# Five nodes to a run of 128 edge slots in the count tiles of a graph network

**Profile.** How to read it: one execution, slowest core, us unless ns; L and a number is a source line. 1 busy time by engine, 2 the same in 40 slices (tenths; PEclk the granted TensorE clock), 3 DMA queues, 4 the chain that set the end, 5 groups by cost and what they waited for, 6 DMA issues and landing times.

```text
span 4462.9 us, 66610 instructions
## 1 busy us (share of the span) xinstructions
PE 3021.2 (68%) x26545; PEld 2771.2 (62%) x26545; DVE 1930.8 (43%) x4856; ACT 795.8 (18%) x1708; POOL 1887.0 (42%) x1911
## 2 busy tenths in 40 slices
PE   1376666666766677737777777777857777777777
PEld 1265556666666566636667666666846766666667
DVE  9476667777777677742233332323301111111112
ACT  5122222222222223332111111111100000000000
POOL 6654444454454452033443344444144444444441
PEclk9987888888887788857787888887868878877788
DMA  4334333343434343343333333233453333333334
GB/s 118 84 101 110 98 100 112 97 116 101 115 100 114 96 116 104 111 125 120 113 100 113 113 112 130 88 129 115 149 127 127 112 122 118 113 124 113 112 128 124
DMA packets 341546, 504.30 MB, mean 113 GB/s; under 512 B 278786, under 2 KB 284344, under 8 KB 316401
## 3 DMA queue, kind: packets, MB, share of 16 engines
q1 hardware_dynamic: 280102, 402.60, 27.6%
q0 software_dynamic: 60512, 94.12, 9.8%
q10 hardware_dynamic: 616, 3.20, 0.3%
HBM read 362.65 MB, written 137.13 MB: 112 GB/s over the span
## 4 chain that ended last, share of the span: by engine, by line
PE 51%; another core or an unknown queue 16%; DVE 14%; issue 14%; ACT 2%; DVEq 1%; DMA 1%; SPq 0%; POOL 0%; ACTq 0%; POOLq 0%
PE psum L1105 34%; PE psum L1085 6%; DVE arena L958 4%; PE psum L1127 3%; PE psum L1120 3%; DVE arena L984 2%; DVE arena L955 2%; DVE arena L968 1%; PE psum L1068 1%; DVEq L1017 1%; ACT arena L1205 1%; PE psum L1140 1%; PE psum L1190 1%; PE psum L1186 1%
## 5 line engine op out<-in xcount | busy, mean ns | idle before, releaser
L1266 POOL DMA_INDIRECT arena<-table,srcT x1840 | 1799.8, 978 | 2248.8 <-PE psum L1127 1626.5
L1105 PE MATMUL psum<-arena 125*125 125x193 bf16 (+1 forms) x19200 | 2378.8, 274 | 385.6 <-issue 335.6
L1105 PEld LDWEIGHTS psum<-arena 125*125 125x125 fp8e4 x19200 | 2112.3, 157 | 491.6 <-issue 448.9
L1085 PE MATMUL psum<-arena 128*125 128x200 f16 x2272 | 609.4, 287 | 573.7 <-issue 290.0
L958 DVE TENSOR_SCALAR arena<-iota,keyT,oddT 128x200 f16<-128x200 f16 x2272 | 697.5, 335 | 601.3 <-remote 326.7
L1205 ACT CAST arena<-psum 125x400 uint16<-125x400 f32 x1136 | 548.8, 492 | 2131.8 <-PE psum L1085 1192.0
L1085 PEld LDWEIGHTS psum<-arena 128*125 128x125 f16 x2272 | 345.1, 157 | 660.5 <-issue 349.9
L955 DVE TENSOR_TENSOR arena<-modT,psum 128x500 f16<-128x500 f16 x568 | 376.3, 663 | 0.1
L1001 DVE TENSOR_REDUCE arena<-psum 125x64 f32<-125x192 f32 x192 | 67.2, 350 | 581.6 <-PE psum L1105 291.6
L968 DVE SCALAR_TENSOR_TENSOR arena<-relT,psum 128x960 bf16<-128x960 f16 x272 | 310.7, 1142 | 0.0
L984 DVE TENSOR_TENSOR arena<-arena 128x650 f32<-128x650 f32 (+1 forms) x334 | 274.4, 821 | 4.3 <-DMA arena<-in_edge_attr_dram 4.2
(11 more groups left out here) (217 smaller groups left out, 1037.0 us busy)
## 6 DMA issues: line engine op xcount, KB each, us to landing
arena<-counts SPq DMA_DIRECT2D x121, 1600.0 KB
counts<-arena SPq DMA_DIRECT2D x71, 1600.0 KB
arena<-in_edge_attr_dram SPq DMA_DIRECT2D x166, 320.0 KB
arena<-table,srcT POOLq DMA_INDIRECT x1840
table<-arena SPq DMA_DIRECT2D x8, 1050.0 KB
table<-arena SPq DMA_DIRECT2D x25, 168.0 KB
arena<-table SPq DMA_DIRECT2D x4, 1050.0 KB
arena<-in_x_dram ACTq DMA_DIRECT2D x4, 700.0 KB
```

What stands on the lines that cost most here:

```text
L1085: pe.matmul(to, ob(v // NB4 % NOB)[:, v % NB4, :], oh(v % NOH).rearrange("p (j m) -> p j m", m=2), start=True, stop=True).then_inc(p_bld, 1)
L1105: last = pe.matmul(ps_v[n % 2][0:PN, 0:xc], A(slot)[0:PN, j, 0:PN], Xs[0:PN, j, 0:xc], start=(j == 0), stop=(j == J - 1))
L1266: pool.indirect_dma_start(out=gbuf(slot)[0:parts, t, :], out_offset=None, in_=tables[k], in_offset=bass.IndirectOffsetOnAxis(ap=idx, axis= ...
```

**Starting point.**

| what | value |
|---|---|
| time, median of 3 | 2981.77 us (2980.24 to 2989.39) |
| span of the profiled execution | 4462.9 us |
| TensorE busy / matmuls | 3021.2 us (68%) / 26545 |
| VectorE busy / instructions | 1930.8 us (43%) / 4856 |
| ScalarE busy / instructions | 795.8 us (18%) / 1708 |
| GpSimd busy / instructions | 1887.0 us (42%) / 1911 |
| chain that ended last | TensorE 51%, VectorE 14%, issue 14% |
| its largest lines | L1105 34%, L1085 6%, L958 4%, L984 4% |
| count matmuls, L1105 | 19200, mean 274 ns, busy 2378.8 us |
| builds, L1085 | 2272, busy 609.4 us |
| copies out of PSUM, L1205 | 1136, mean 492 ns, busy 548.8 us |
| gathers, L1266 | 1840, mean 978 ns |

**Reference program.**

```
msg = node_feats[src] + edge_feats              # layer 0
agg = segment_sum(msg, dst, num_segments=n)
h   = batchnorm(relu(agg @ W1 + b1) @ W2 + b2)

def gcn_conv(x, W, b):                          # layer 1, twice
    xw  = x @ W
    msg = xw[src] * enorm[:, None]              # enorm = dis[src] * dis[dst]
    return segment_sum(msg, dst, num_segments=n) + b
```

**Patch.** A run covers five nodes, so a tile has 25 runs instead of 32, and ten nodes of two runs lie in five PSUM numbers. The first run of a pair writes numbers 0 to 2, the second adds to numbers 2 to 4; the middle one holds a node of each. The one-hot `oh` is 300 wide instead of 200. The last run of a tile stands alone and is copied out as three numbers. `ob` takes five runs in one operation. The run lists have 14 columns of 128 instead of 18, no longer padded per tile. The core of the diff:

```diff
-SUB = 4
-NSUB = 32
+SUB = 5
+NSUB = 25
+NWORD = 5
-NB4 = 4
+NB4 = 5
...
-                if i % 2:
+                if i % 2 or i == NSUB - 1:
                     act.append((t + 0.2, "evict", (b, q, i)))
...
-    KC = J * SUB // 2
+    KC = J * (SUB + 1) // 2
+    NEV = (NSUB + 1) // 2
...
-        ps_b = [psum[:, i, 0:2 * KC] for i in range(NBANK)]
+        ps_b = [psum[:, i, 0:J * NWORD] for i in range(NBANK)]
...
         def dve_late_constants():
-            (tile_p: 6 operations)
+            (sub, side: 9 operations, where a run's first node falls in its pair)
...
         def dve_first_rows():
-            (node to tile and run: 8 operations)
+            (node to run: 3 operations)
...
         def dve_keys(h):
             V(dve.tensor_scalar(rel, rel, 0.0, SUB - 1.0, ALU.max, ALU.min))
+            V(dve.tensor_tensor(by_run(rel), by_run(rel), per_run(run_f[:, 5, :], c0, c1), ALU.add))
             V(dve.tensor_scalar(upper, rel, 2.0, None, ALU.is_ge))
+            V(dve.scalar_tensor_tensor(out=upper, in0=rel, scalar=4.0, in1=upper, op0=ALU.is_ge, op1=ALU.add))
...
-                    pair, s = v // 2, v % 2
-                    if s == 0 and pair >= NBANK:
+                    i = v % NSUB
+                    pair, side = v // NSUB * NEV + i // 2, i % 2
+                    if side == 0 and pair >= NBANK:
                         pe.wait_ge(a_ev, pair - NBANK + 1)
...
-                    to = ps_b[pair % NBANK][0:PN, :].rearrange("p (j s m) -> p j s m", s=2, m=2)[:, :, s, :]
-                    pe.matmul(to, ob(v // NB4 % NOB)[:, v % NB4, :], oh(v % NOH).rearrange("p (j m) -> p j m", m=2), start=True,
-                              stop=True).then_inc(p_bld, 1)
+                    to = ps_b[pair % NBANK][0:PN, :].rearrange("p (j m) -> p j m", m=NWORD)
+                    pe.matmul(to[:, :, 2 * side:2 * side + 3], ob(v // NB4 % NOB)[:, v % NB4, :],
+                              oh(v % NOH).rearrange("p (j m) -> p j m", m=3), start=(side == 0),
+                              stop=(side == 1 or i == NSUB - 1), skip_group_check=True).then_inc(p_bld, 1)
...
-                    act.copy(A2(slot)[0:PN, :, i // 2 * SUB:(i // 2 + 1) * SUB],
-                             ps_b[b // 2 % NBANK][0:PN, :].rearrange("p (j x) -> p j x", x=SUB)).then_inc(a_ev, 1)
+                    n_w, at = NWORD if i % 2 else 3, b // NSUB * NEV + i // 2
+                    act.copy(A2(slot)[0:PN, :, i // 2 * NWORD:i // 2 * NWORD + n_w],
+                             ps_b[at % NBANK][0:PN, :].rearrange("p (j x) -> p j x", x=NWORD)[:, :, 0:n_w]).then_inc(
+                                 a_ev, 1)
```

More of the change, by code:

```diff
@@ L13 @@
 U16 = mybir.dt.uint16
+U8 = mybir.dt.uint8
 X = mybir.AxisListType.X
@@ L192, in bass_gnn_preln_kernel @@
     R = (E - G * P * NT) // 2
-    assert N == J * PN and 1 < R <= P and E == G * P * NT + 2 * R and (NSUB - 1) * SUB < PN <= NSUB * SUB == P
+    assert N == J * PN and 1 < R <= P and E == G * P * NT + 2 * R and NSUB * SUB == PN and NSUB % 2 == 1
     NG = G + 1
@@ L208, in bass_gnn_preln_kernel @@
     SHIFT = RED * NSUB
-    assert NSUB % NB4 == 0 and NB4 * PN % 2 == 0 and 2 * KC <= 512 and NROW * P <= E and NC * P <= 5 * 512 and D0 % NA == 2 and NSUB % 2 == 0
-    assert NBLD - SEED <= 2048 and SUB == 4 and P % NSUB == 0
+    assert NSUB % NB4 == 0 and J * NWORD <= 512 and NROW * P <= E and NC * P <= 5 * 512 and D0 % NA == 2
+    assert NBLD - SEED <= 2048 and SUB == 5 == NWORD and 2 * NWORD * (NSUB // 2) + SUB + 1 <= P
     pe, act, dve, pool, sp = nc.tensor, nc.scalar, nc.vector, nc.gpsimd, nc.sync
@@ L233, in bass_gnn_preln_kernel @@
         o_ob = o_oh + NOH * n_oh
-        n_ob = NB4 * PN // 2
+        n_ob = (NB4 * PN + 1) // 2
         o_hb = o_ob + NOB * n_ob
@@ L263, in bass_gnn_preln_kernel @@
         relT = sb("relT", [P, NT, G], F16)
-        keyT = sb("keyT", [P, NBLD], F16)
+        keyT = sb("keyT", [P, NBLD + NBLD % 2], F16)
         modT = sb("modT", [P, NBLD], F16)
@@ L276, in bass_gnn_preln_kernel @@
         rowf = sb("rowf", [P, 1])
-        tile_p = sb("tile_p", [P, 2])
         ident = sb("ident", [P, P])
@@ L330, in ob @@
         def ob(k):
-            return part(o_ob, k, n_ob).bitcast(F16).rearrange("p (n d) -> p n d", d=PN)
+            return part(o_ob, k, n_ob).bitcast(F16)[:, 0:NB4 * PN].rearrange("p (n d) -> p n d", d=PN)
         def ebuf(k, i=0):
@@ L469, in bass_gnn_preln_kernel @@
         iota = arena[:, o_r:o_r + P]
[L470 to L476, removed]
+        run_f = arena[:, o_r + P:o_r + P + 6 * NC].rearrange("p (i c) -> p i c", c=NC)
+        run_i = arena[:, o_r + P + 6 * NC:o_r + P + 7 * NC].bitcast(I32)
+        run_b = arena[:, o_r + P + 7 * NC:o_r + P + 8 * NC].bitcast(I32)
+        o_f = o_r + P + 8 * NC
+        first_f = arena[:, o_f:o_f + NRB].rearrange("p (i c) -> p i c", c=NRB)
+        run_first = arena[:, o_f + NRB:o_f + 2 * NRB].bitcast(I32)
+        o_n = o_f + 2 * NRB
         less_m, scale_b = (arena[0:PN, o_n + i * J:o_n + (i + 1) * J] for i in range(2))
@@ L546, in pool_iotas @@
             pool.iota(seed_k, pattern=[[1, KC]], base=1, channel_multiplier=0).then_inc(k_iota, 1)
-            pool.iota(run_i, pattern=[[P // NSUB * PN, NC]], base=0, channel_multiplier=SUB).then_inc(k_iota, 1)
+            pool.iota(run_i, pattern=[[P * SUB, NC]], base=0, channel_multiplier=SUB).then_inc(k_iota, 1)
             pool.iota(iota_si[:, 0:NB0], pattern=[[1, NB0]], base=-SEED, channel_multiplier=0).then_inc(k_iota, 1)
@@ L571, in dve_late_constants @@
             bound, late, limit = run_f[:, 0, :], run_f[:, 3, :], run_f[:, 2, :]
[L572 to L577, removed]
             V(dve.tensor_scalar(late, bound, float(D0 * PN), None, ALU.is_ge))
@@ L581, in dve_late_constants @@
             V(dve.tensor_scalar(limit, late, float((QG[1] - QG[0]) * EG), float(QG[0] * EG), ALU.mult, ALU.add))
+            sub, side = run_f[:, 4, :], run_f[:, 5, :]
+            V(dve.tensor_scalar(sub, bound, 1.0 / PN, 0.5 / PN - 0.5, ALU.mult, ALU.add))
+            V(dve.tensor_scalar(sub, sub, MAGIC, None, ALU.add))
+            V(dve.tensor_scalar(sub, sub, MAGIC, None, ALU.subtract))
+            V(dve.scalar_tensor_tensor(out=sub, in0=sub, scalar=-float(PN), in1=bound, op0=ALU.mult, op1=ALU.add))
+            V(dve.tensor_scalar(side, sub, 0.5 / SUB, 0.25 / SUB - 0.5, ALU.mult, ALU.add))
+            V(dve.tensor_scalar(side, side, MAGIC, None, ALU.add))
+            V(dve.tensor_scalar(side, side, MAGIC, None, ALU.subtract))
+            V(dve.scalar_tensor_tensor(out=side, in0=side, scalar=-2.0 * SUB, in1=sub, op0=ALU.mult, op1=ALU.add))
+            V(dve.tensor_scalar(side, side, 1.0 / SUB, None, ALU.mult))
         def dve_first_rows():
-            node, tile, four = (first_f[:, i, :] for i in range(3))
+            node = first_f[:, 0, :]
             dve.wait_ge(l_first, 16)
             V(dve.tensor_copy(node, run_first))
[L589 to L596, removed]
+            V(dve.tensor_scalar(node, node, 1.0 / SUB, 0.5 / SUB - 0.5, ALU.mult, ALU.add))
+            V(dve.tensor_scalar(node, node, MAGIC, None, ALU.add))
+            V(dve.tensor_scalar(node, node, MAGIC, None, ALU.subtract))
             V(dve.tensor_scalar(node, node, 0.5 - SEED, None, ALU.add))
@@ L691, in dve_keys @@
                 v_mod, 1)
-            V(dve.scalar_tensor_tensor(out=flo, in0=flo, scalar=SUB / 2.0, in1=upper, op0=ALU.mult, op1=ALU.add))
+            V(dve.scalar_tensor_tensor(out=flo, in0=flo, scalar=(SUB + 1) / 2.0, in1=upper, op0=ALU.mult, op1=ALU.add))
             dve.scalar_tensor_tensor(out=key, in0=flo, scalar=1.0, in1=ok, op0=ALU.add, op1=ALU.mult).then_inc(
@@ L910, in bass_gnn_preln_kernel @@
                     b += NSUB
-                    last_b[k, q] = b // 2
+                    last_b[k, q] = b // NSUB * NEV
                 else:
@@ L1138, in pe_pass @@
                     else:
-                        pe.wait_ge(a_ev, NB0 // 2)
+                        pe.wait_ge(a_ev, NB0 // NSUB * NEV)
                     pe.matmul(ps_m(v), w01[:, :], hcol(c), start=True, stop=True).then_inc(p_hid, 1)
@@ L1165, in pe_pass @@
                     else:
-                        pe.wait_ge(a_ev, NBLD // 2)
+                        pe.wait_ge(a_ev, NBLD // NSUB * NEV)
                     pe_nodes(ps_n(v), c, w11 if k == 1 else w12b).then_inc(p_node, 1)
```

**Forecast.** Either TensorE or VectorE was taken to limit the first pass: +30 +10 -12, about +28 us, or -10 +10 -12, about -12; weighted +3 us, giving 2984 us, range 2945 to 3018.

**Effect.** New time over old: 0.977, so faster.

The changed kernel takes 2915.34 us (2908.32 to 2919.49), the kernel before 2982.14 us on the same chip: a ratio of 0.977, 95% interval 0.974 to 0.979. It is 67 us faster, where no change was forecast.

The account below looks back on a forecast made before the run.

Parts of the forecast that it names:

- That VectorE or TensorE may end the wait in the first pass: First pass: VectorE busy 105 of 150 us, TensorE 103, so either may end the wait.
- VectorE's saving per tile, 0 to -0.4 us: Count tiles: 225 elements more (+0.24 us), ten operations fewer at 20 to 65 ns; over 54 first-pass tiles 0 to -22 us.
- That a second one-hot follows after 0.23 us: VectorE, building count tiles: two one-hots together take 0.56 us, so the second one adds only 0.23 us.
- The setup's saving of 12 us: Setup: 18 columns of runs become 14, about -10 us of VectorE elements and eight gathers fewer; part hidden, counted -12 us.
- TensorE's added columns, +30 us in the first pass: First pass, 54 tiles: 1,100 more build columns per tile on TensorE, some 30 us of about 40 at granted clock 0.82.
- TensorE's added columns, +10 us in the second pass: Second pass, 17 tiles: 1,100 more build columns per tile on TensorE, 10 us of about 40 at granted clock 0.82.

**Why the prediction was wrong.**

The kernel ended at 2915 us, 67 us faster than before, where 2984 us was forecast with a range of 2945 to 3018. The main cause is VectorE's load in the first pass: it fell by 117 us of busy time (1187 to 1070), and TensorE's waits for VectorE there fell from 223 to 83 us. The kernel before with five of its eight 500-element VectorE operations (`ob`) per tile left out, and all its builds kept, took 2865 us, 121 us less. The changed kernel with VectorE work added whose result nobody reads was slower: 2947 us (32 more) with seven more one-hots (`oh`) of 200 columns per tile, 2964 us (49 more) with three more of the 625-element operations. In the terms of the forecast's sum, the first pass gave -95 us where -10 to +30 was counted, the second and third together +23 for +10, and setup 0 for -12.

**That VectorE or TensorE may end the wait in the first pass: right, but not evenly.** The two were taken as equally busy, from a profile that was stretched. In the profile of the kernel before that isn't stretched, VectorE is busy 93% of the first pass, TensorE 81%, and TensorE's waits were for VectorE.

**VectorE's saving per tile, 0 to -0.4 us: the step that failed.** It took one price per element, 1.08 ns, from two different operations, the 663 ns of `ob` with 500 elements and the 338 ns of the one-hot `oh` with 200. But the first has an operand in PSUM and the second runs from SBUF in 16 bits. The one-hot went from 200 to 300 columns for 14 ns (338 to 352), 0.14 ns an element by its mean duration; the other, from 500 to 625 elements, paid 131 ns, 1.05 ns an element. So the one-hot is mostly fixed cost, and 7 of 32 of it went away: per tile 32 x 338 + 8 x 660 ns became 25 x 352 + 5 x 791, 16.1 to 12.8 us, where the forecast had at most 0.4 us. By busy time, with overlaps counted once, it is 117 / 54 = 2.2 us a tile.

The Trainium skill's "VectorE: DVE Perf Modes", section "The perf-mode tier table", sets the two forms apart: `tensor_scalar` with bf16 in SBUF at four times the basic rate, `tensor_tensor` with a PSUM operand at the basic rate. The trace agrees on the order, for one-hots in fp16: with them written 200 wide in place of 300, VectorE was busy 36 us less in the first pass, 0.28 ns a column, against 1.05 ns an element for the other form.

**That a second one-hot follows after 0.23 us: read rightly, but split wrongly.** It held for most of them: in the first pass before, 1,589 of 1,687 one-hots started before the VectorE operation ahead of them had ended, and seven one-hots more per tile made VectorE busy 0.24 us longer for each. But in the prediction the 200 elements took 0.22 of the 0.23 us, at 1.08 ns each, which left 20 ns for the operation itself, and 65 ns at most were counted for it. At the measured 0.28 ns a column they take 0.06 us, and the operation keeps some 0.18 (an estimate from these two runs). By these prices, seven one-hots fewer save 1.3 us a tile, 1,100 one-hot columns more cost 0.3, and 875 elements fewer of the other form save 0.9: 1.9 of the 2.2 us.

**The setup's saving of 12 us: not found.** The first gather starts 4 us earlier (107 for 111 us), the first count matmul at 143 us in both. Up to there VectorE is busy 122 us in place of 127, but between the first gather and the first count matmul TensorE waits 8.6 us for gathered rows in place of 4.1, about the 4 us that were won.

**TensorE's added columns, +30 us in the first pass: right in size, in part by luck.** Counted from the start of one matmul to the start of the next, builds took 222 us there in place of 191. The other matmuls took 19 us less, at a granted clock of 0.96 in place of 0.93, so that TensorE's busy time rose by 13 us only. At the prices of the second pass, in the next paragraph, 54 tiles would have paid 56 us (an estimate); in the first pass a build took 0.113 us before and 0.169 after, as the granted clock rose between them.

**TensorE's added columns, +10 us in the second pass: mis-sized.** The second and third passes together are 23 us longer, and TensorE is at 97% there, so its builds count in full. A build of 200 columns was followed by the next matmul after 0.09 us, one of 300 after 0.15 to 0.16. Before, then after, in the second pass at the upper clock:

```profile
1900.72 0.25 PE L1085 MATMUL psum<-arena 128*125 128x200 f16 x1
1900.81 0.85 PE L1105 MATMUL psum<-arena 125*125 125x193 bf16 x8
```

```profile
1807.74 0.33 PE L1089 MATMUL psum<-arena 128*125 128x300 f16 x1
1807.90 1.20 PE L1110 MATMUL psum<-arena 125*125 125x193 bf16 x12
```

By the means of the second pass, 0.090 and 0.157 us, 17 tiles cost 17 x (25 x 0.157 - 32 x 0.090) = 18 us more, not 10; why a build of 300 columns takes more than its columns at the upper clock of 2.4 GHz, 0.125 us, was not tried, and some 5 us of the 23 aren't traced.

**What was not foreseen: the gathers take back a part.** With VectorE lighter, GpSimd's 782 gathers of the first pass became a limit beside it: they follow each other every 1.46 us with hardly a wait for a free buffer, and TensorE waits 41 us for them. The change also made each gather longer, 1.086 to 1.157 us. With two gathers of ten left out the changed kernel took 2868 us, 47 us less; with one-hots written 200 wide 2860 us, 56 us less, and a gather took 1.082 us again.

**What to carry to other kernels.**

Price an operation by the slope of its own form: two rows of different operations don't make a cost per element. Where an operation is mostly fixed cost, fewer and wider ones are nearly free for that engine, though not for its neighbours (here TensorE's builds paid 31 us in the first pass and 18 in the second, and the gathers 0.07 us each). After relieving the engine that sets the pace, look in the new chain for what caps it, before the next change is planned.

**What the runs showed of the hardware.**

The width of a VectorE operation changed how long GpSimd took to issue a gather. By the trace of the first pass, gathers that had over half of their first 0.9 us under one-hots took 1.01 us at 200 columns before and 1.17 us at 300 after, and 0.99 us again when the changed kernel wrote 200 columns. Under the subtraction of two SBUF operands with a 32-bit result (L984, now L987) they took 1.48 and 1.53 us; under the operations with a PSUM operand (L955 and L968; now L958 and L971) 0.95 to 1.03; with VectorE idle 0.94. The Trainium skill's "Advanced Engine Details and Errata", section "VectorE Performance Modes", says that VectorE's second SBUF port is shared with GpSimd, so that two-port instructions and GpSimd's block each other, and that two-port modes need source and destination in SBUF. The short gathers under operations with a PSUM operand agree with it. The subtraction is a `tensor_tensor`, to which the table of that section gives no two-port mode, and here it held gathers up most; whether its two SBUF operands take the shared port was not tried. That one-hots of 200 columns hold a gather up so little isn't explained either, and no run here shows which mode they ran in. Nor does the width alone set the mean gather: it was 1.19 us when operations with a PSUM operand were added, and 1.231 us when two gathers of ten were left out, and why is open.

Shorter waits came with a higher granted clock of TensorE. With five of the eight 500-element operations per tile left out of the kernel before, as many matmuls of the same shapes kept TensorE busy in the first pass for 995 us in place of 1037, at a granted clock of 0.95 in place of 0.93.
